# Attention with PV work in every second tile, transposes over three rotating banks, and a shorter chain to the exponential

**Profile.** One profiled execution on the slowest core, in us unless ns is written; L12 is line 12 of the kernel. 1 busy time (PEld: TensorE's weight loads), 2 busy tenths in 40 slices (PEclk: granted clock), 3 DMA queues, 4 the chain that ended last, 5 costly groups with the idle time before them and its releaser, 6 DMA issues. The chain is left out here.

```text
span 2210.5 us, 44054 instructions
## 1 busy us (share of the span) xinstructions
PE 2141.0 (97%) x14112; PEld 1566.2 (71%) x14112; DVE 1550.5 (70%) x2811; ACT 1183.7 (54%) x2067; POOL 845.0 (38%) x1147
## 2 busy tenths in 40 slices
PE   7999979999999999999999998988999999999999
PEld 5888856666666666666666665866888887888887
DVE  6354449999999999999999996444555564556553
ACT  1222248888888888888888886231222222222222
POOL 1122126666666666666666665651101011011010
PEclk9999989999999999999999999998999999999999
DMA  6665385544545544555644442775334334344341
GB/s 242 234 236 182 153 242 163 159 107 136 155 139 160 165 116 129 145 149 150 168 127 130 131 150 87 271 261 186 133 129 153 127 121 155 99 152 147 106 134 58
DMA packets 163205, 342.02 MB, mean 155 GB/s; under 512 B 19250, under 2 KB 52018, under 8 KB 161074
## 3 DMA queue, kind: packets, MB, share of 16 engines
q1 hardware_dynamic: 115570, 265.39, 40.1%
q10 hardware_dynamic: 47552, 75.52, 9.3%
HBM read 265.34 MB, written 75.50 MB: 154 GB/s over the span
## 5 line engine op out<-in xcount | busy, mean ns | idle before, releaser
L612 ACT ACTIVATE xs<-xs,exp_bias 128x1024 f32<-128x1024 f32 x512 | 588.3, 1149 | 173.6 <-POOL exp_bias L548 165.0
L572 DVE CUSTOM_DVE_ANT_0 xs<-scores_ps,bias_sb 128x1024 f32<-128x1024 f32 x512 | 625.8, 1222 | 78.2 <-PE scores_ps L637 77.2
L541 POOL TENSOR_SCALAR xs<-xs,inv_sum 128x1024 f32<-128x1024 f32 x512 | 576.1, 1125 | 264.4 <-DVE inv_sum L562 264.2
L649 PEld LDWEIGHTS pT_ps<-ident,xs 128*128 128x128 f32 x4096 | 440.0, 141 | 219.1 <-issue 211.8
L649 PE MATMUL pT_ps<-ident,xs 128*128 128x128 f32 x4096 | 557.5, 279 | 8.7 <-DVE probsT L474 4.0
L637 PE MATMUL scores_ps<-k_pack,q_pack 128*128 128x512 f32 x1024 | 367.4, 441 | 13.1 <-DMA k_pack<-k_scr 12.2
L1051 ACT ACTIVATE h_full<-h_ps,b_sb 128x512 f32<-128x512 f32 x128 | 88.1, 688 | 529.0 <-PE h_ps L1117 529.0
L474 DVE COPY probsT<-pT_ps 128x512 f32<-128x512 f32 x512 | 351.4, 686 | 18.1 <-PE pT_ps L649 18.0
L1117 PE MATMUL h_ps<-zT,w_hi 128*128 128x512 f32 x1024 | 318.4, 392 | 11.3 <-DVE w_lo L1074 9.1
L661 PE MATMUL y_ps<-probsT,v_sb 128*32 128x256 f32 x4096 | 312.4, 389 | 0.6 <-ACT y_stage L599 0.6
L1086 DVE TENSOR_TENSOR h_lo<-h_full,h_hi 128x512 fp32r<-128x512 f32 x128 | 95.1, 743 | 298.3 <-ACT h_hi L1054 298.3
(11 more groups left out here) (93 smaller groups left out, 2263.4 us busy)
## 6 DMA issues: line engine op xcount, KB each, us to landing
bias_sb<-bias SPq DMA_DIRECT2D x128, 512.0 KB, 5.7
q_pack<-q_scr SPq DMA_DIRECT2D x128, 256.0 KB, 4.8
k_pack<-k_scr SPq DMA_DIRECT2D x128, 256.0 KB, 5.3
w_raw<-W1c SPq DMA_DIRECT2D x128, 256.0 KB, 2.7
w_raw<-W SPq DMA_DIRECT2D x128, 256.0 KB, 2.9
k_scr<-qk_out ACTq DMA_DIRECT2D x32, 512.0 KB, 3.4
q_scr<-qk_out ACTq DMA_DIRECT2D x32, 512.0 KB, 7.6
cin<-ctxT SPq DMA_DIRECT2D x8, 1024.0 KB, 5.5
```

The lines of the kernel that those rows point to most:

```text
L541: pool.tensor_scalar(xs[:, i, :], xs[:, i, :], inv_sum[:, i:i + 1], 0.0, ALU.mult, ALU.add).then_inc(normalised, 1)
L572: dve.tensor_tensor_reduce(out=xs[:, j % NX, :], in0=scores_ps[:, j % 2, :], in1=bias_sb[:, qt, :], scale=1.0, scalar=-3.4e38, op0=ALU.add ...
L612: act.activation(xs[:, i, :], xs[:, i, :], ACT.Exp, bias=exp_bias[:, i:i + 1], scale=INV_SCALE, accum_out=row_sum[:, i:i + 1]).then_inc(ex ...
L649: last = pe.transpose(pT_ps[:, pT_bank(j, half), k * P:(k + 1) * P], xs[:, j % NX, kt * P:(kt + 1) * P], ident[:, :])
```

**Starting point.**

- time, median of 3 runs: 2212.46 us (2212.09 to 2214.63)
- span of the profiled execution: 2210.5 us
- TensorE busy over the span: 2141.0 us (97%)
- VectorE busy: 1550.5 us (70%)
- ScalarE busy: 1183.7 us (54%)
- GpSimd busy: 845.0 us (38%)
- 500 to 1200 us, inside attention: 341 tiles; busy TensorE 696.95, VectorE 645.74, ScalarE 594.30, GpSimd 447.91 us; granted clock 1.00
- VectorE, one tile's parts (mean): bias and maximum 1222 ns, copy 686 ns, reciprocal 153 ns
- ScalarE, one tile's parts (mean): exponential 1149 ns, copy 580 ns
- GpSimd, one tile's parts (mean): normalise 1125 ns, exp bias 191 ns

**Computes.**

```python
def _L0_xattn_ref(x_q, x_kv, position_bias, W_q, W_kv, W_proj):      # 4 x 1024 x 512, 16 heads of 32
    ...
    attn = jnp.einsum('bhqd,bhkd->bhqk', q, k)
    attn = attn + position_bias                                      # one bias per head, for all batches
    attn = attn / SCALE
    attn = jax.nn.softmax(attn, axis=-1)
    y = jnp.einsum('bhqk,bhkd->bhqd', attn, v)
    y = y.transpose(0, 2, 1, 3).reshape(B, Tq, C)
    return y @ W_proj

x = x + jnp.tanh(g_xattn[0]) * _L0_xattn_ref(_layernorm(x, axis=-1), ctx_1024, ...)
x = x + jnp.tanh(g_ffn[0]) * _L0_ffn_ref(_layernorm(x, axis=-1), ...)    # one of 8 experts per batch
```

**Change tried.** PV takes two key blocks in every second tile and none in the others. The halves of the transposes rotate over the three PSUM banks; each waits for the copy that emptied its bank three halves earlier. VectorE's pass scales by -INV_SCALE and takes the minimum, which is the bias of the exponential itself, so GpSimd's small instruction and its semaphore go, and ScalarE waits for VectorE. Reciprocals are done for two tiles at once, and GpSimd normalises them one after the other. The transposes lag by five tiles, and the copy and store of an output group move by one tile.

```diff
--- before.py
+++ after.py
@@ -422,9 +422,9 @@
 
     NQ, NKT = T // P, S // P
     TILES = B * NQ
-    LAG = 4
-    PV0 = NQ + LAG + 2
-    KEYS_AT = ((0,), (1, 2), (3,), (4,), (5,), (6,), (7,), ())
+    LAG = 5
+    PV0 = NQ + LAG + 1
+    KEYS_AT = ((), (0, 1), (), (2, 3), (), (4, 5), (), (6, 7))
     NX = 8
     QW = T // 4
     with ExitStack() as c:
@@ -439,7 +439,7 @@
         k_pack = sb("k_pack", [P, B, S], F32R)
         v_sb = sb("v_sb", [P, B, NKT, DH])
         xs = sb("xs", [P, NX, S])
-        row_max, exp_bias = sb("row_max", [P, NX]), sb("exp_bias", [P, NX])
+        exp_bias = sb("exp_bias", [P, NX])
         row_sum, inv_sum = sb("row_sum", [P, NX]), sb("inv_sum", [P, NX])
         probsT = sb("probsT", [P, 2, NKT, T])
         y_stage = proj.y_stage
@@ -451,7 +451,7 @@
         pack_loaded = [sem(f"pack_loaded{b}") for b in range(B)]
         v_loaded = [sem(f"v_loaded{b}") for b in range(B)]
         bias_loaded = [sem(f"bias_loaded{i}") for i in range(NQ)]
-        scores_ready, biased, exp_bias_ready = sem("scores_ready"), sem("biased"), sem("exp_bias_ready")
+        scores_ready, biased = sem("scores_ready"), sem("biased")
         exp_ready, inverted, normalised, pT_ready = sem("exp_ready"), sem("inverted"), sem("normalised"), sem("pT_ready")
         dve_copied, act_copied = sem("dve_copied"), sem("act_copied")
         pv_ready, y_taken = sem("pv_ready"), sem("y_taken")
@@ -459,7 +459,8 @@
         block = c.enter_context(nc.Block())
 
         def pT_bank(j, half):
-            return j % 2 if half else 2
+
+            return (2 * j + half) % 3
 
         def copy_half(eng, copy, done, h, j, half):
 
@@ -535,31 +536,22 @@
 
         @block.gpsimd
         def _(pool):
-            def normalise(n, i):
-
-                wait_apart(pool, inverted, n + 1)
-                pool.tensor_scalar(xs[:, i, :], xs[:, i, :], inv_sum[:, i:i + 1], 0.0, ALU.mult, ALU.add
-                                   ).then_inc(normalised, 1)
-
             def body(h):
-                for j in range(TILES):
-                    n, i = TILES * h + j, j % NX
-                    wait_apart(pool, biased, n + 1)
-                    pool.tensor_scalar(exp_bias[:, i:i + 1], row_max[:, i:i + 1], -INV_SCALE, 0.0, ALU.mult, ALU.add
-                                       ).then_inc(exp_bias_ready, 1)
-                    if not (isinstance(h, int) and n < 2):
-                        normalise(n - 2, (j - 2) % NX)
+                for j in range(0, TILES, 2):
+                    pair, i = (TILES // 2) * h + j // 2, j % NX
+                    wait_apart(pool, inverted, pair + 1)
+                    for k in (i, i + 1):
+                        pool.tensor_scalar(xs[:, k, :], xs[:, k, :], inv_sum[:, k:k + 1], 0.0, ALU.mult, ALU.add
+                                           ).then_inc(normalised, 1)
 
             repeat(pool, H, body)
-            for i in (NX - 2, NX - 1):
-                normalise(TILES * H - NX + i, i)
 
         @block.vector
         def _(dve):
-            def invert(n, i):
-
-                dve.wait_ge(exp_ready, n + 1)
-                dve.reciprocal(inv_sum[:, i:i + 1], row_sum[:, i:i + 1]).then_inc(inverted, 1)
+            def invert(pair, i):
+
+                dve.wait_ge(exp_ready, 2 * pair + 2)
+                dve.reciprocal(inv_sum[:, i:i + 2], row_sum[:, i:i + 2]).then_inc(inverted, 1)
 
             def body(h):
                 for j in range(TILES):
@@ -570,15 +562,14 @@
                     wait_count(dve, pT_ready, 2 * (n - NX + 1))
                     wait_apart(dve, scores_ready, n + 1)
                     dve.tensor_tensor_reduce(out=xs[:, j % NX, :], in0=scores_ps[:, j % 2, :], in1=bias_sb[:, qt, :],
-                                             scale=1.0, scalar=-3.4e38, op0=ALU.add, op1=ALU.max,
-                                             accum_out=row_max[:, j % NX:j % NX + 1]).then_inc(biased, 1)
+                                             scale=-INV_SCALE, scalar=3.4e38, op0=ALU.add, op1=ALU.min,
+                                             accum_out=exp_bias[:, j % NX:j % NX + 1]).then_inc(biased, 1)
                     copy_half(dve, dve.tensor_copy, dve_copied, h, j, 0)
-                    if not (isinstance(h, int) and n < 2):
-                        invert(n - 2, (j - 2) % NX)
+                    if j % 2 and not (isinstance(h, int) and n < 2):
+                        invert((TILES // 2) * h + j // 2 - 1, (j - 3) % NX)
 
             repeat(dve, H, body)
-            for i in (NX - 2, NX - 1):
-                invert(TILES * H - NX + i, i)
+            invert(TILES // 2 * H - 1, NX - 2)
             for j in range(LAG):
                 copy_half(dve, dve.tensor_copy, dve_copied, H, j, 0)
             dve.wait_ge(proj.wp_loaded, 16)
@@ -608,15 +599,15 @@
                 for j in range(TILES):
                     n, i = TILES * h + j, j % NX
                     b, qt = j // NQ, j % NQ
-                    act.wait_ge(exp_bias_ready, n + 1)
-                    act.activation(xs[:, i, :], xs[:, i, :], ACT.Exp, bias=exp_bias[:, i:i + 1], scale=INV_SCALE,
+                    act.wait_ge(biased, n + 1)
+                    act.activation(xs[:, i, :], xs[:, i, :], ACT.Exp, bias=exp_bias[:, i:i + 1], scale=-1.0,
                                    accum_out=row_sum[:, i:i + 1]).then_inc(exp_ready, 1)
                     copy_half(act, copy, act_copied, h, j, 1)
                     if not (isinstance(h, int) and h == 0 and b < 2):
 
-                        if qt == 3:
+                        if qt == 4:
                             take_output(B * h + b - 2, b % 2)
-                        elif qt == 5:
+                        elif qt == 6:
                             store_output(B * h + b - 2, b % 2, (b - 2) % B, h if b >= 2 else h - 1)
 
             repeat(act, H, body)
@@ -639,11 +630,18 @@
                                      start=True, stop=True)
                 last.then_inc(scores_ready, 1)
 
+            def bank_free(n, j, half):
+
+                u = 2 * j + half
+                before = u - 3 if u >= 3 else (63, 61, 62)[u] - 2 * TILES
+                tile = n - j + before // 2
+                if not (isinstance(tile, int) and tile < 0):
+                    pe.wait_ge(act_copied if before % 2 else dve_copied, tile + 1)
+
             def transposes(n, j):
                 pe.wait_ge(normalised, n + 1)
-                for half, copied in enumerate((dve_copied, act_copied)):
-
-                    wait_count(pe, copied, n - 1 if half == 1 else n)
+                for half in range(2):
+                    bank_free(n, j, half)
                     for k in range(4):
                         kt = 4 * half + k
                         last = pe.transpose(pT_ps[:, pT_bank(j, half), k * P:(k + 1) * P],
```

**Effect.** New time over old: 0.9772, so faster.

The changed kernel takes 2162.45 us (2160.69 to 2164.47) against 2212.34 us: ratio 0.9772 [0.9759, 0.9784], about 50 us less. The time lies in the forecast range, but 24 us above the forecast 2138 us.

What follows compares the result with a forecast made beforehand. TensorE's order was taken to bound attention: pairs of 3.77 us against 4.11 save 0.34 us times some 249 pairs, 84 us; less about 10 us for near ties, 74 remain, giving 2138 us, range 2120 to 2175.

Steps and rivals of the forecast that it cites:

- TensorE bounds the stage: Attention, 500 to 1200 us: TensorE's order sets the pace, busy 696.95 of 700 us against VectorE's 645.74.
- Regrouping alone gives almost nothing: PV key blocks in attention: four pairs of 2.49 + 1.61 us are 16.4 us, the same as before the change.
- The tile without PV at 1.28 us: Attention tile without PV, rotating banks: 0.45 us for two score products plus 0.83 makes 1.28 us, against 1.61 before.
- Waits worth 10 us: Transpose banks in attention: near ties with ScalarE's copies should return about 10 us of the 84 us gain.
- ScalarE just in time, VectorE keeping up: Attention: ScalarE's copy ready some 0.1 us before its bank is wanted; VectorE needs 3.63 us per pair, under 3.77.
- The way to a slower kernel, pairs of 4.2 us: Attention: long tiles starve VectorE, short ones wait for banks; pairs take 4.2 us, kernel 2235 us; chance of slower 0.04.

**Why the prediction was right in direction and 24 us too low.**

**The cause of the gain.** TensorE's order set the pace of the attention stage, and grouping PV in every second tile plus rotating the transposes over three PSUM banks shortened its group of eight tiles from 16.45 to 15.33 us. The kernel before with these two parts alone took 2166.8 us, against 2214.8 for the kernel before beside it; the whole change took 2162.5 against 2212.3. Grouping alone took 2185.5 us, 27 less; the shorter chain, paired reciprocals and a lag of five on top of the grouping, with the old banks, took 2185.9 us, nothing more. Rotation on top of the grouping brought another 19 to 21 us (2185.5 to 2166.8; ratios 0.9877 and 0.9784). Rotation as done here needs the grouping: with the whole change but the key blocks in their old places the kernel took 2228.5 us, since only one tile in eight is then without PV and gains some 0.27 us, while the first such tile of a head waits 1.4 us for its bank. Some 11 us of that time come from a take of PV's output that stood one tile too late there.

**TensorE bounds the stage: right.** From 500 to 1200 us its busy time is 688 us, and the tile with two key blocks still takes 2.49 us. Busy time alone would not show it: with grouping and the old banks it read 700.00 of 700 us although a wait stood in every tile without PV, so the steps from tile to tile decide.

**"Regrouping alone gives almost nothing": wrong.** This step failed. The prediction took the old 1.61 us of the tile without PV as fixed and found 4 x (2.49 + 1.61) = 16.4 us. Run alone, the grouping made the group 15.98 us and saved 27 us. The 1.61 held a wait for VectorE's copy, and that copy was itself held by the bias pass: behind a one-block tile it started 0.79 us after the transposes that feed it, behind a two-block tile 0.69 us. So the tile shrank to 1.50 us, four times a group. The error does not move the forecast, since the tile with rotating banks was priced by itself; it gave to the rotation the whole gain, of which the grouping alone brings 27 us.

**The tile without PV at 1.28 us: mis-sized.** It measured 1.34. Its two 512-column products were put at 0.45 us, by their spacing of 0.23 in the projection stage, and its eight transposes at 0.83. Here scores to transposes took 0.55 us with no wait named, and the transposes 0.79 us (medians of 178 tiles), so the one term was 0.10 us too low and the other 0.04 too high. The projection listing, read a few lines further, has the longer spacing already (shown in the last part). 0.06 us times 249 pairs is 15 us of the 24. The Trainium skill, page "TensorE: Matmul & The Clock Gate", section "Back-to-back issue gap", gives N/2.4 + 2.5 ns as the gap of an isolated product at 2.4 GHz, some 216 ns at 512 columns, and 131 ns for a sustained stream. The 0.23 us of these float32r products is near the first figure and not the second, and the 0.31 us of the first product behind transposes is near neither.

**Waits worth 10 us: half of what came.** The prediction set 10 us aside for near ties between ScalarE's copies and the banks. The waits were about 20 us: a head took 62.6 us where four undisturbed groups are 61.3, so 1.3 us a head. The 10 us too few here and the 15 of the mis-sized tile make up the 24. Of the 1.3 us a head, 1.0 is one wait that the prediction missed; the rest are small waits, most of them also on copies of ScalarE. The 64 halves of a head do not divide by three, so the first half of a head's first tile uses the bank of the half just before it, and TensorE waits for ScalarE's copy of that half, which runs behind an exponential: a step of 3.48 us instead of 2.49. With the last four banks of a head taken as 0, 1, 0, 2 the step was 2.49 us and the kernel took 2151.7 us, 11 us less. The diff had it in plain sight: the bank at the start of a head is looked up from half 63, one half back. The wait itself has to stay, as the bank would otherwise be overwritten before it is copied. The Trainium skill, page "PSUM — Partial Sum Buffer", section "PSUM bank collisions raise a hardware error", asks besides that accesses be guarded by bank and quadrant; no run here tried a bank without its guard.

**ScalarE just in time, VectorE keeping up: right, but for the margin.** Groups away from the seam hold 15.33 to 15.47 us. The prediction counted 0.1 us to spare for ScalarE's copy; in most tiles without PV it ends 0.52 us before the transposes that need its bank, and where TensorE waits for a copy, 0.14 us pass from its end to the transposes, so 0.38 us are to spare. With the old chain to the exponential (VectorE, then GpSimd, then ScalarE) the copy ends 0.19 us ahead, and pairs still stay near 3.83 us: that kernel, with the lag of five, took 2174.3 us.

**The way to a slower kernel, pairs of 4.2 us:** it did not come about. In the mean over the heads no pair away from the seam is above 3.97 us; single pairs just behind the start of a head reach 4.11 us, and once 4.39.

**Left open:** why the kernel with the old chain is 7.5 us slower with a lag of five than with a lag of four (2174.3 and 2166.8 us).

**What to carry to other kernels.**

A wait that a row shows is a fact of the order around it: before an order is changed, ask what held the releaser, since moving long and short pieces can shift that too. Where buffers rotate inside a loop body, check the seam: a body whose use count is no multiple of the number of buffers has one place per iteration where a buffer comes back too soon, and the order of the last few uses decides whose copy is waited for. Here the lighter VectorE and GpSimd bought nothing while TensorE did not wait for them (2185.9 against 2185.5 us with the old banks), and 3 to 12 us once it did.

**What the hardware showed that was not expected.**

A float32r product right behind transposes takes longer to the next instruction than one behind its like. In the projection stage of the kernel before, right behind eight transposes that start at 200.91:
```profile
201.71 0.48 PE L370 MATMUL out_ps<-wkv_hi,c_hi 128*128 128x512 f32 x1
202.02 0.40 PE L370 MATMUL out_ps<-wkv_lo,c_hi 128*128 128x512 f32 x1
202.25 0.39 PE L370 MATMUL out_ps<-wkv_hi,c_lo 128*128 128x512 f32 x1
```
The first product behind the transposes takes 0.31 us to the next, the second 0.23. In attention every pair of score products stands behind transposes: 0.31 + 0.23 = 0.54 us, and 0.55 was measured. In the changed kernel the second product starts 0.31 us after the first, and the transposes 0.24 us after the second (medians). In a timeline cut at 815.00 the pair that starts at 814.43 shows the same: its second product starts at 814.75. Why the first is longer no run here tells.
